# The matmul engine's loop of the fourth stage, with its turning point moved by two steps

## What was changed

The order of TensorE's matmuls stays as it is. The loop now begins two steps later in that order: two pointwise steps stand in front of it, its 48 turns hold all convolution steps, and in the last turn two pointwise steps past the end are done (of codes that lie in the buffers already; nobody reads what they write). For these two, VectorE raises `p4_quant` and `p4_relu` once more, each at one point of its own closing sequence. The two convolution steps that were written out in the first pass, and the two written out behind the loop, are gone from the program's text.

```diff
             for u in range(NPAIR):
                 dve_pair4(NB - 1, u, last=True)
+            dve.sem_inc(p4_quant, 1)
             dve_evac4(NB - 1, NSTEP - 2)
+            dve.sem_inc(p4_relu, 1)
             lowest4(NPAIR - 2)
             dve_evac4(NB - 1, NSTEP - 1)
@@
-            def pe_pass4(n, first=False):
-
-                for k in range(PASS2):
-                    if k % 2 == 0:
-                        pe.wait_ge(p4_quant, 2 * n + (k // 2 + 1))
-                    pe.wait_ge(p4_relu, PASS2 * n + (k + HEAD4_RELU))
-                    pointwise4(half_f16[k // 2], k % 2).then_inc(p4_pw, 1)
-                    if k >= 2:
-                        conv4(n, k - 2)
-                    elif not first:
-                        conv4(n - 1, k + 2)
-
-            pe_pass4(0, first=True)
-            with pe.Fori(1, NB * NPASS2) as n:
-                pe_pass4(n)
-            for k in range(2, PASS2):
-                conv4(NB * NPASS2 - 1, k)
+            def pw4(n, k):
+                if k % 2 == 0:
+                    pe.wait_ge(p4_quant, 2 * n + (k // 2 + 1))
+                pe.wait_ge(p4_relu, PASS2 * n + (k + HEAD4_RELU))
+                pointwise4(half_f16[k // 2], k % 2).then_inc(p4_pw, 1)
+
+            pw4(0, 0)
+            pw4(0, 1)
+            with pe.Fori(0, NB * NPASS2) as n:
+                for k in range(PASS2):
+                    pw4(n + (k + 2) // PASS2, (k + 2) % PASS2)
+                    conv4(n, k)
```

## What the kernel has to compute

```python
def fake_quant(x, bits):
    qmax = float(2 ** (bits - 1) - 1)
    scale = jnp.maximum(jnp.max(jnp.abs(x)) / qmax, 1e-08)
    return jnp.clip(jnp.round(x / scale), -qmax - 1.0, qmax) * scale

def qconv(x, w, b, groups, pad):          # 8-bit activations, 4-bit weights
    y = conv(fake_quant(x, 8), fake_quant(w, 4), pad, groups)
    return y + b[None, :, None, None]

# x: (8, 128, 192, 192) float32, w1 and w2: 3x3 depthwise, p1 and p2: 1x1
y = qconv(x, w1, b1, groups=128, pad=1)
y = relu(qconv(y, p1, pb1, groups=1, pad=0))
y = qconv(y, w2, b2, groups=128, pad=1)
out = relu(qconv(y, p2, pb2, groups=1, pad=0)) + x
```

## Where the time went without the edit

| what | value |
|---|---|
| time, median of 3 runs | 2679.72 us (2679.32 to 2680.55) |
| the profiled execution: its own time, its span | 2681.77 us, 2680.0 us |
| busy share of TensorE, VectorE, ScalarE, DMA from 1600 to 1700 us | 87%, 90%, 92%, 91% |
| DMA share from 1850 to 2000 us (fifth stage) | 101%, 429 to 430 GB/s |
| a convolution step of the steady stretch (144 matmuls, L939) | 1.89 us |
| an eviction by VectorE there (L673) | 0.55 to 0.56 us |
| DMA queue q8, kind instruction | 15 packets, 0.25 MB |
| DMA queue q14, kind instruction | 20 packets, 0.16 MB |

### Its profile

How to read it: one execution, slowest core, us unless ns; L and a number is a source line. 1 busy time by engine, 2 the same in 40 slices (tenths; PEclk the granted TensorE clock), 3 DMA queues, 4 the chain that set the end, 5 groups by cost and what they waited for, 6 DMA issues and landing times.

```text
span 2680.0 us, 106559 instructions
## 1 busy us (share of the span) xinstructions
PE 1392.0 (52%) x48290; PEld 801.3 (30%) x48290; DVE 1951.8 (73%) x1565; ACT 1430.9 (53%) x1187; POOL 129.4 (5%) x175
## 2 busy tenths in 40 slices
PE   0000038787777577777888888873322223222232
PEld 0000026555545422224555555551101011001010
DVE  8999979887777889996888888876444445444454
ACT  0000028666665588886999999974333333333332
POOL 0000002111111100000000000000000000000000
PEclk9999999988888899998999999996555565555555
DMA  9999979999999588885999999999999999999999
GB/s 395 427 426 426 427 320 426 428 427 427 398 384 389 205 281 291 291 284 163 261 262 260 263 258 264 262 321 377 429 430 429 429 430 429 429 429 430 429 428 409
DMA packets 147347, 969.62 MB, mean 362 GB/s; under 512 B 12912, under 2 KB 13168, under 8 KB 86896
## 3 DMA queue, kind: packets, MB, share of 16 engines
q1 hardware_dynamic: 126576, 742.71, 73.5%
q10 hardware_dynamic: 20736, 226.50, 20.0%
HBM read 667.17 MB, written 301.99 MB: 362 GB/s over the span
## 4 chain that ended last, share of the span: by engine, by line
DMA 50%; DVE 20%; PE 17%; issue 9%; ACT 3%; SPq 1%; DVEq 0%; ACTq 0%; POOL 0%; POOLq 0%
DMA arena<-ints 24%; DMA arena<-x 23%; PE psum L939 7%; DVE arena L686 6%; DVE arena L727 3%; DVE arena L650 3%; PE psum L949 3%; PE psum L925 2%; DMA out<-arena 2%; ACT arena L812 2%; PE psum L990 2%; DVE arena L546 2%; DVE col L495 2%; PE psum L985 1%; PE psum L986 1%
## 5 line engine op out<-in xcount | busy, mean ns | idle before, releaser
L925 PE MATMUL psum<-arena,diag_pair 32*64 32x384 f16 x18432 | 427.5, 339 | 484.4 <-DVE arena L514 369.5
L881 ACT ACTIVATE arena<-psum,col 128x1536 f32<-128x1536 f32 x192 | 301.3, 1627 | 555.6 <-PE psum L956 460.5
L956 PE MATMUL psum<-arena,pw_mat 128*128 128x384 f16 x768 | 241.0, 472 | 615.1 <-DVE arena L662 545.7
L759 ACT ACTIVATE arena<-psum 128x1536 int16<-128x1536 f32 (+1 forms) x384 | 430.1, 1128 | 185.7 <-PE psum L925 122.8
L925 PEld LDWEIGHTS psum<-arena,diag_pair 32*64 32x64 f16 x18432 | 298.6, 109 | 613.1 <-issue 388.0
L662 DVE TENSOR_SCALAR arena<-arena,col 128x6144 int16<-128x6144 int16 x48 | 90.1, 1879 | 430.7 <-DMA arena<-ints 430.7
L939 PE MATMUL psum<-arena,diag 32*32 32x384 f16 x27648 | 368.3, 328 | 42.3 <-ACT arena L759 27.9
L939 PEld LDWEIGHTS psum<-arena,diag 32*32 32x32 f16 x27648 | 300.6, 88 | 151.2 <-issue 130.5
L495 DVE TENSOR_REDUCE col<-arena 128x1 f32<-128x3072 f32 x96 | 321.7, 3353 | 29.3 <-DMA arena<-x 28.7
L727 DVE TENSOR_TENSOR arena<-arena 128x3072 f32<-128x3072 f32 x96 | 318.0, 3352 | 16.4 <-ACT arena L881 16.3
L843 ACT ACTIVATE arena<-psum,col 128x1536 int16<-128x1536 f32 x192 | 313.8, 1635 | 19.1 <-PE psum L949 6.5
(11 more groups left out here) (88 smaller groups left out, 977.5 us busy)
## 6 DMA issues: line engine op xcount, KB each, us to landing
arena<-x SPq DMA_DIRECT2D x280, 1536.0 KB, 36.0
arena<-ints SPq DMA_DIRECT2D x144, 1536.0 KB, 10.8
out<-arena ACTq DMA_DIRECT2D x96, 1536.0 KB, 14.2
ints<-arena ACTq DMA_DIRECT2D x48, 1536.0 KB, 11.9
ints<-arena SPq DMA_DIRECT2D x192, 384.0 KB, 6.2
pww<-pw_w SPq DMA_DIRECT2D x1, 128.0 KB, 2.2
eye_sb<-eyes SPq DMA_DIRECT2D x1, 80.0 KB, 2.2
dwwq<-dw_q SPq DMA_DIRECT2D x1, 45.0 KB, 2.0
```

What stands on the lines that cost most here:

```text
L759: nc.scalar.activation(dst, psum[:, bank:bank + banks, 0:TE], ACT.Copy, scale=BITS_ONE).then_inc(evacuated, 1)
L881: nc.scalar.activation(dst, src, ACT.Relu, bias=obias, scale=oscale).then_inc(p5_relu, 1)
L925: last = nc.tensor.matmul(dst.rearrange("p (r w) -> p r w", w=W), diag_pair[i * QUAD:(i + 1) * QUAD, 3 * m + kw, :], four_apart(img1_f16, ...
L956: last = nc.tensor.matmul(psum[:, bank + j, 0:TE], pw_mat[:, 1, :], src, start=True, stop=True)
```

## On the chip

Change in run time: -0.28%.

| | before | after |
|---|---|---|
| time, median | 2680.12 us (8 runs) | 2672.12 us (8 runs) |
| ratio, after to before | | 0.9972, 95% interval 0.9963 to 0.9981 |
| span of the profiled execution | 2680.0 us | 2670.8 us |
| first pointwise step to eighth convolution step (TensorE) | 1202.31 to 1244.61, 42.30 us | 1203.21 to 1240.52, 37.31 us |
| eighth convolution step to the last but two | 548.67 us | 548.75 us |

The kernel became 7.5 us faster by the ratio (5.1 to 9.9 us), 8.0 us by the medians. The table splits the fourth stage of the two profiled executions at steps that both have: the beginning gave 5.0 us, the middle nothing, the end 5.9 us. Against these 10.8 us stand 0.9 us by which the first pointwise step came later and 0.7 us in the fifth stage; so the spans differ by 9.2 us.

What follows compares the result with a forecast made beforehand. The prediction took VectorE's codes to pace the steady stretch and DMA to bound the fifth stage, which moves forward with the fourth stage's end. Gains of 3.7 us (end) and 4.8 us (beginning) sum to 8.5: 2671 us, range 2666 to 2677.

Steps and rivals of the forecast that it cites:

- The steady stretch: Fourth stage's middle: both possible loop turns wait for VectorE's codes (0.49, 0.45 us), so 6.03 us per two steps stands.
- The end: Fourth stage's last steps: breaks of 1.12 and 5.33 us go; end at about 1804.4 instead of 1808.09 us, 3.7 us earlier.
- the price of the superfluous pointwise steps: End of fourth stage: first can start when VectorE's maximum ends, 1798.24 us; they add 3.4 us (1804.4 against 1801.0).
- The late text: Last convolution step: idle times of 1.12 and 5.33 us read as TensorE's instructions arriving late on a nearly full DMA.
- The rival that the prediction named for the other side: Late instructions hang on crowded DMA, both end stalls stay, superfluous steps add 3.4 us: 2683 us; no separate chance given.
- the part that carried the sum: Fourth stage, both ends: stalls belong to code run for the first time and should go within a loop turned 47 times.
- The beginning: Fourth stage's first convolution steps: four run new code instead of six (30.1 us against 18.1 warm); gain 4.8 us.
- The sum: Whole kernel: gains at both ends of the fourth stage together 8.5 us, giving 2671 us.

## Afterwards

### Why the prediction was right in its sum and wrong in two of its steps

The main cause of the measured 7.5 to 8 us is that TensorE has four convolution steps less to run from text that it meets for the first time. Such text comes in pieces, and TensorE stands idle between them (below, a break: idle time in a row of matmuls, in which it waits for no other engine). Two of the steps stood at the beginning of the fourth stage and two at its end; at both places the other engines wait for them: up to the eighth convolution step VectorE waited 21.4 us and ScalarE 14.3 us for the convolution, and for the last step they stood idle 7.81 and 8.96 us. With one turn of four steps written out again in front, the kernel took 2681.29 us; with the last turn written out behind the loop, without the two superfluous steps, 2683.85 us; the changed kernel takes 2672.12. Each time the loss sits where the text was added. The DMA rows bear out that the breaks are waits for instructions: each of the 33 breaks of 0.25 us or more in the five traces (the old kernel, the new one and three variants) ends 1.2 to 1.6 us after the end of a packet of 16,384 bytes on the instruction queue, and where the loop of the old or the new kernel turns, from the eighth convolution step to the last but two, that queue moved none.

- **The steady stretch was forecast to stay, and it did.** Between the eighth convolution step and the last but two it took 548.67 us before and 548.75 after. TensorE waits about half a microsecond for VectorE's codes ahead of both pointwise steps that the loop could turn at, room enough for the turn to stay hidden; what a turn costs by itself no run here shows.
- **The end was forecast at 3.7 us of gain; it gave 5.9.** The term that was mis-sized is the price of the superfluous pointwise steps, the two past the end in the last turn. The prediction let the first of them wait until VectorE's running maximum ended, and priced both at 3.4 us. But the semaphore was raised about when that maximum started: the pointwise step began 0.19 us after the start of the maximum, 1.57 us before its end. Without breaks the old end, from the start of the last convolution step but two, would have taken 7.7 us (1793.28 to about 1800.96, the last step's start at 1799.07 and 1.89 us); the new one took 8.96, so the two steps cost 1.3 us, all of it at the first.
- **The late text was read as the fault of a nearly full DMA, and that reading was wrong.** With the three large loads at the end held back until the last convolution step, the DMA engines were a tenth busy in the second half of the long break; it still took 4.78 us (5.33 before), and the time stayed at 2680.05 us. The packet of instructions that ended it took 0.90 us, as before with the DMA at a share of 0.96; it set out late, 2.4 us into the break, and 3.0 us before. At the beginning, breaks of 2.09 and 0.77 us came at a DMA share of 0.01. The rival that the prediction named for the other side (late instructions hang on the crowded DMA, both breaks at the end stay, and the superfluous steps come on top: 2683 us) rested on that reading too and falls with it; the end has no break left. Right was the part that carried the sum: the breaks are those of new text, and a turn that has run before has none.
- **The beginning was forecast at 4.8 us, and the pair of profiles has 5.0**: 42.30 us before to the eighth convolution step, 37.31 after. The breaks fell from 7.9 to 4.3 us and TensorE's busy time by 2.3 us, while its waits for other engines grew by 0.9. But the stretch varies: with the loads held back, which leaves TensorE's program as it was, it took 39.76 us, and with the last turn written out, which leaves the new beginning as it is, 35.42. The means of two are 41.0 and 36.4 us, 4.7 us apart, but the pairs lie 2.5 to 6.9 apart, so that the nearness of the two numbers is partly luck.
- **The sum was forecast at 8.5 us; measured were 7.5 by the ratio, 8.0 by the medians.** The two ends together gave 10.8 us in the profiles, of which 1.6 went in stages that the change does not touch. These vary by as much from run to run: in five executions the first pointwise step of the stage came between 1201.96 and 1203.28 us, and the fifth stage took 857.7 to 860.1 us. That the sum came this near is luck in part: the 2.2 us by which the end was forecast too low were mostly made up by these 1.6. The fifth stage did not take the gain back. It is bound by DMA, at a share of 1.00 in both profiles, but it can only begin with the new scale, and from the end of the last convolution step to its first pointwise step it took 14.21 us before and 14.17 after.

A packet of the instruction queue has 16,384 bytes here, and a break came about every 126 to 128 matmuls with their weight loads. The Trainium skill, page "Runtime: NRT & Kernel Launch", section "Instruction fetch mechanics", says that instructions are refilled in blocks of 16 KiB, which are 256 instructions; the traces agree. At the end, before, TensorE used up 128 matmuls of new text within 1.7 us of one break and then stood 5.33 us, and one more turn of the loop written out cost 9.2 us. The same section of the Trainium skill calls the cost of a block's boundary mostly hidden, and, since a taken branch may have to wait for its target, prefers unrolled text; here the measurement decides otherwise.

What stays open is what sets the time of a piece. Successive pieces came 3.4 to 6.5 us apart at the beginning and 5.6 to 7.0 us at the end, in stretches with much and with little DMA traffic. The transfer is a small part of it: the packets in front of the breaks took 0.9 to 1.4 us each. Why a packet sets out when it does, no run here shows.

### What to carry to other kernels

Where an engine's instructions are many and short, as in 144 small matmuls to a step, a loop's first and last turns written out are not free: each runs from new text, at the two places where, here, VectorE and ScalarE were waiting for it. Look for idle time released by "issue" in the first turns and behind the loop, count the instructions between breaks, see whether a packet of the instruction queue ends shortly before each break does, and let the loop hold those steps too, at the price of a few superfluous ones. An operation that only raises a semaphore, on VectorE here, should not be priced as if it waited for the operation in front of it; read in the trace when its waiter starts. For the same reason it does not tell the waiter that the operation in front of it is done; here nobody reads what the waiter computes.

### What the runs showed of the hardware

- New text reached TensorE in pieces of about 256 instructions (126 to 128 matmuls with their weight loads, one packet of 16,384 bytes), 3.4 to 7.0 us apart, whereas 128 matmuls of a warm step (144 in 1.89 us) take 1.7 us and, with the waits of the steady stretch, about 2.7 us. The loop of four convolution steps, some 1,200 instructions, adds no break once it has run: 548.75 us for 182 steps without a packet of that queue, and 11 packets in the whole run.
- A late piece was late in setting out more than in transit: the packet inside the break of 5.33 us started 3.0 us into it, took 0.90 us at a DMA share of 0.96, and TensorE went on 1.5 us after its end; at a DMA share of 0.37 a packet took 0.90 us too.
- A semaphore raised by an instruction of its own on VectorE let TensorE start 0.1 to 0.2 us after the preceding operation began; in the longer case that operation still ran for 1.57 us.
- A break can cost more than its length. TensorE's granted clock was 0.50, the lower of its two levels (1.2 of 2.4 GHz), from 1237 to 1242 us in the kernel before, behind a break of 2.93 us, and the convolution step that came whole behind it took 2.80 us in place of 1.89.
